# Moving-average taps summed by halving additions, with loads, weight splits and tables placed elsewhere

### Which function is being tuned?

```python
def moving_average(x, delta, alpha, beta, gamma, omega):      # x: (16, 512, 128), 16 states
    p, a = sigmoid(delta), sigmoid(alpha)
    kernel = p * beta * exp(arange(512) * log(1 - p * a))      # (128, 16, 512)
    k = einsum('dnl,dn->dl', kernel, gamma * sqrt(1 / 16))     # the taps, summed over the states
    return causal_convolution(x, k) + x * omega                # by rfft / irfft of length 1024

def layer(x, ...):                                             # 2 layers, 8 heads of 64, window 64
    q, k, v = split(shift_token(x) @ wqkv, 3)                  # second half of the channels moved by one token
    q, k = rotary_xpos(l2norm(q) * q_scale, l2norm(k) * k_scale)
    x = x + local_attention(q, k, v) @ wo                      # own and previous window, causal
    h = layernorm(shift_token(x)) * ln_g + ln_b
    a, g = split(h @ w1 + b1, 2)                               # hidden 341
    return x + (a * gelu(g)) @ w2 + b2

x = x + moving_average(layernorm(x), ...)
x = x + both_layers(layernorm(x))
```

### What does the change do?

The sum over 16 states becomes four halving additions per tile of 128 taps. The parameters are loaded before x, and the other loads change their order; `scl` gets its own buffer and `xs` takes the place of state 0 of `taps`. The sum of the bias terms on TensorE (`shift_bias`) moves ahead of the first tap transposes, and its VectorE part becomes two additions instead of twelve. On GpSimd the first table is made before the QKV split, the second after all the other splits. The ORDER lists are also changed: apart from a rotation, in which a lag grows by one for names now at the front of a slot, the real moves are `mlp_in` ahead of `shift_in` on SyncE, `project_out` ahead of `project_qk` on TensorE, and `add_attention` ahead of `rotate_q` and `conv_own` ahead of `normalise_out` on VectorE.

```diff
-SP_ORDER = [("shift_in", 0), ("store", 8), ("mlp_in", 5), ("shift_v", 2)]
-PE_ORDER = [("values", 4), ("mlp_up", 6), ("score", 2), ("transpose_out", 4), ("transpose_in", 0), ("conv_back", 1),
-            ("transpose_p", 3), ("project_qk", 0), ("project_out", 4), ("project_v", 0), ("mlp_down", 6),
-            ("transpose_qk", 1), ("mlp_transpose", 5)]
+SP_ORDER = [("mlp_in", 5), ("shift_in", 0), ("store", 8), ("shift_v", 2)]
+PE_ORDER = [("conv_back", 2), ("transpose_p", 4), ("project_out", 5), ("project_qk", 1), ("project_v", 1),
+            ("mlp_down", 7), ("transpose_qk", 2), ("mlp_transpose", 6), ("values", 4), ("mlp_up", 6), ("score", 2),
+            ("transpose_out", 4), ("transpose_in", 0)]
...
-DVE_ORDER = [("rotate_q", 3), ("mlp_mean", 8), ("add_attention", 7), ("conv_mean", 4), ("rotate_k", 3),
...
+DVE_ORDER = [("conv_before", 3), ("add_attention", 7), ("rotate_q", 3), ("mlp_mean", 8), ("conv_mean", 4),
...
-POOL_ORDER = [("scale_k", 1), ("mlp_rstd", 5), ("norm_z", 1), ("mlp_norm", 5), ("add_q", 0), ("add_k", 0),
-              ("mlp_bias", 5), ("norms", 0), ("rstd_z", 0)]
+POOL_ORDER = [("rstd_z", 88), ("scale_k", 88), ("mlp_rstd", 92), ("weights_low", 0), ("mlp_norm", 92),
+              ("norm_z", 88), ("add_q", 87), ("mlp_bias", 92), ("add_k", 87), ("norms", 87)]
...
+            sp.dma_start(par[:, :, :], T["par"]).then_inc(par_in, 16)
             load_x(0)
-            sp.dma_start(par[:, :, :], T["par"]).then_inc(par_in, 16)
...
@@ PE prologue
             transform_y(0)
-            for tile in range(2):
-                transpose_taps(tile)
-                transform_taps(tile)
+            shift_bias()
+            issued["shift_bias"] += 1
+            transpose_taps(0)
+            transform_taps(0)
+            transform_taps(1)
             transform_y(1)
             transform_back(0)
-            for tile in range(2, 4):
-                transpose_taps(tile)
-            for tile in range(2, 4):
-                transform_taps(tile)
-            shift_bias()
-            issued["shift_bias"] += 1
+            transpose_taps(1)
+            transform_taps(2)
+            transform_taps(3)
@@ ACT prologue
-            wqkv_high(0)
             need(act, grown, 8)
...
             for n in range(STATES):
                 grow_act(8, n)
-                if n == 1:
-                    copy_taps(0)
-                if n == 7:
-                    copy_taps(1)
...
+            wqkv_high(0)
+            act.wait_ge(lb_mm, 1)
             for l in range(LAYERS):
                 w1_high(l)
+            copy_taps()
             wqkv_high(1)
@@ DVE sum_taps
-                last = nc.vector.tensor_reduce(kernel_taps[:, cols], taps[:, :, cols].rearrange("p n t -> p t n"), AX.X, ALU.add)
+                partial, left = taps[:, :, cols], STATES
+                while left > 1:
+                    left //= 2
+                    target = kernel_taps[:, cols].unsqueeze(1) if left == 1 else partial_taps[:, left:2 * left, :]
+                    last = nc.vector.tensor_tensor(target, partial[:, 0:left, :], partial[:, left:2 * left, :], ALU.add)
+                    if left > 1 or tile == 0:
+                        added["count"] += 1
+                        last.then_inc(halved, 1)
+                        need(dve, halved, added["count"])
+                    partial = target
@@ DVE prologue
-            stats_y(0)
-
             dve.wait_ge(gate_done, 1)
...
-            pair_mean(0, 0)
-            stats_y(1)
+            stats_y(0)
             dve.wait_ge(par_done, 1)
             for j in range(DOUBLINGS - 1):
-                if j == 2:
-                    pair_mean(1, 0)
                 grow(j, STATES if j < 7 else DVE_GROWS)
                 next_power(j)
+                if j == 1:
+                    stats_y(1)
                 if j == 3:
-                    stats_y(2)
+                    pair_mean(0, 0)
+                if j == 4:
+                    pair_mean(1, 0)
             sum_taps(0)
+            stats_y(2)
+            sum_taps(1)
             pair_mean(2, 0)
             stats_y(3)
-            sum_taps(1)
-            pair_mean(3, 0)
...
+            copy_taps()
+            pair_mean(3, 0)
+            shift_biases()
             copy_spectrum()
             multiply(0, 0)
             need(dve, product_done, 1)
             combine(image[:, 0]).then_inc(combined, 1)
             sum_taps(2)
+            add_span(0)
             sum_taps(3)
-            add_span(0)
             for i in range(2):
                 pair_mean(i, 1)
-            shift_biases()
@@ POOL prologue
+            tables(0)
+            need(pool, combined, 1)
             for part in range(3):
                 wqkv_low(0, part)
-            for l in range(LAYERS):
-                tables(l)
             for i in range(2):
                 pair_rstd(i, 1)
+            need(pool, summed, FTILES)
+            pool.memset(xs[0:1, 0, DH:D], 0.0).then_inc(pad_done, 1)
+            for i in range(2):
                 pair_norm(i, 1)
-            for l in range(LAYERS):
-                w1_low(l)
-            for part in range(3):
-                wqkv_low(1, part)
+
+            def weights_low(m, b, l, r):
+
+                if m < LAYERS:
+                    w1_low(m)
+                elif m == LAYERS:
+                    for part in range(3):
+                        wqkv_low(1, part)
+                elif m == LAYERS + 1:
+                    tables(1)
```

More of the change, by code:

```diff
@@ L47 @@
 ROWS = WINDOW + 1
-SP_ORDER = [("shift_in", 0), ("store", 8), ("mlp_in", 5), ("shift_v", 2)]
-PE_ORDER = [("values", 4), ("mlp_up", 6), ("score", 2), ("transpose_out", 4), ("transpose_in", 0), ("conv_back", 1),
-            ("transpose_p", 3), ("project_qk", 0), ("project_out", 4), ("project_v", 0), ("mlp_down", 6),
-            ("transpose_qk", 1), ("mlp_transpose", 5)]
-ACT_ORDER = [("softmax_exp", 3), ("copy_v", 1), ("square", 1), ("mlp_high", 6), ("copy_qkt", 2), ("mlp_gelu", 6),
-             ("input_high", 0), ("copy_out", 4), ("copy_p_low", 3)]
-DVE_ORDER = [("rotate_q", 3), ("mlp_mean", 8), ("add_attention", 7), ("conv_mean", 4), ("rotate_k", 3),
-             ("mlp_add", 9), ("mlp_low", 8), ("sum_squares", 3), ("normalise_out", 6), ("mlp_hidden", 8),
-             ("maxima", 4), ("conv_own", 0), ("input_low", 2), ("conv_add", 3), ("mlp_stats", 7), ("copy_p_high", 5),
-             ("conv_kernel", 0), ("conv_before", 2)]
-POOL_ORDER = [("scale_k", 1), ("mlp_rstd", 5), ("norm_z", 1), ("mlp_norm", 5), ("add_q", 0), ("add_k", 0),
-              ("mlp_bias", 5), ("norms", 0), ("rstd_z", 0)]
+SP_ORDER = [("mlp_in", 5), ("shift_in", 0), ("store", 8), ("shift_v", 2)]
+PE_ORDER = [("conv_back", 2), ("transpose_p", 4), ("project_out", 5), ("project_qk", 1), ("project_v", 1),
+            ("mlp_down", 7), ("transpose_qk", 2), ("mlp_transpose", 6), ("values", 4), ("mlp_up", 6), ("score", 2),
+            ("transpose_out", 4), ("transpose_in", 0)]
+ACT_ORDER = [("copy_p_low", 4), ("softmax_exp", 3), ("copy_v", 1), ("square", 1), ("mlp_high", 6), ("copy_qkt", 2),
+             ("mlp_gelu", 6), ("input_high", 0), ("copy_out", 4)]
+DVE_ORDER = [("conv_before", 3), ("add_attention", 7), ("rotate_q", 3), ("mlp_mean", 8), ("conv_mean", 4),
+             ("rotate_k", 3), ("mlp_add", 9), ("mlp_low", 8), ("sum_squares", 3), ("conv_own", 0),
+             ("normalise_out", 6), ("mlp_hidden", 8), ("maxima", 4), ("conv_kernel", 0), ("input_low", 2),
+             ("conv_add", 3), ("mlp_stats", 7), ("copy_p_high", 5)]
+POOL_ORDER = [("rstd_z", 88), ("scale_k", 88), ("mlp_rstd", 92), ("weights_low", 0), ("mlp_norm", 92),
+              ("norm_z", 88), ("add_q", 87), ("mlp_bias", 92), ("add_k", 87), ("norms", 87)]
 SLOTS = TOTAL + max(lag for order in (SP_ORDER, PE_ORDER, ACT_ORDER, DVE_ORDER, POOL_ORDER) for _, lag in order)
@@ L121, in build_program @@
         xa = sb("xa", [P, NBLK, D])
-        xs = sb("xs", [P, BLKS, D])
+        xs = taps[:, 0, :].rearrange("p (b d) -> p b d", b=BLKS)
         hT = sb("hT", [P, 2, 2, P], F32R)
@@ L128, in build_program @@
         t2 = sb("t2", [P, 2, 2 * INNER])
-        scl = t1[:, 1, 0:LAYERS * 4 * DH].rearrange("p (l n) -> p l n", l=LAYERS)
+        scl = sb("scl", [P, LAYERS, 4 * DH])
         qk = sb("qk", [P, 2, 2 * INNER])
@@ L139, in build_program @@
         tapsT = sq[:, 0:FTILES * P].rearrange("p (a d) -> p a d", a=FTILES)
+        partial_taps = qk[:, :, :].rearrange("p a n -> p (a n)").rearrange("p (n t) -> p n t", n=STATES)
         kernel_taps = sq[:, FTILES * P:2 * FTILES * P]
@@ L184, in build_program @@
         wave_in, back_in, grown, grown_act, summed = (sem(n) for n in ("wave_in", "back_in", "grown", "grown_act", "summed"))
+        halved = sem("halved")
         taps_mm, taps_copied, spec_mm, spec_copied = (sem(n) for n in ("taps_mm", "taps_copied", "spec_mm", "spec_copied"))
@@ L239, in load_x @@
                 sp.dma_start(x1[:, rows, :], x_d[:, rows, :]).then_inc(x_in[c], 16)
```

(64 more changed lines are left out.)

### What does the profiler show before the change?

The page is one execution under the profiler, slowest core; times in us unless marked ns, Lnnn a source line. Parts: engine busy times, 40 slices in busy tenths (PEclk is TensorE's granted clock), DMA queues, the critical chain, the costliest instruction groups (busy, mean ns, idle before and its releaser), DMA issues. The chain is left out here.

```text
span 305.7 us, 5918 instructions; the slowest of 8 cores (301.8 to 305.7 us)
## 1 busy us (share of the span) xinstructions
PE 225.9 (74%) x2058; PEld 182.9 (60%) x2058; DVE 191.7 (63%) x408; ACT 158.0 (52%) x339; POOL 155.1 (51%) x148
## 2 busy tenths in 40 slices
PE   6728472865779888997799599859977997849255
PEld 2527361643568676776677478748756776748144
DVE  3885988984577777765666457576737765433121
ACT  2085006126574668676566558665865668724010
POOL 3228427589755767644936493655448463020020
PEclk9766796697787999999699969998997999986755
DMA  4990000003201002002100300130011021000100
GB/s 110 317 309 21 0 2 17 0 0 75 50 23 23 3 16 64 2 18 53 37 2 21 69 0 2 37 70 2 9 43 39 1 72 36 13 23 2 34 0 17
DMA packets 17340, 12.51 MB, mean 41 GB/s; under 512 B 10486, under 2 KB 14496, under 8 KB 17312
## 3 DMA queue, kind: packets, MB, share of 16 engines
q1 hardware_dynamic: 17312, 12.14, 15.3%
HBM read 5.79 MB, written 0.52 MB: 21 GB/s over the span
## 5 line engine op out<-in xcount | busy, mean ns | idle before, releaser
L1090 POOL TENSOR_TENSOR rn<-ss,minus_half 128x16 f32<-128x16 f32 x16 | 46.6, 2910 | 17.2 <-DVE ss L914 16.5
L688 ACT ACTIVATE pS<-p_s,nbias,rn 128x128 f32<-128x128 f32 x128 | 46.3, 472 | 0.1
L1071 POOL TENSOR_TENSOR qk<-t 128x512 f32<-128x512 f32 x16 | 20.4, 1275 | 31.6 <-DVE t L893 31.6
L325 PE MATMUL p_qk<-wqkv,hT 128*128 128x512 f32 x96 | 29.2, 443 | 8.2 <-DVE hT L882 8.0
L499 PE MATMUL p_qk<-Vs,pT 128*64 128x65 f32 x256 | 21.9, 250 | 11.3 <-ACT sq L654 11.3
L1097 POOL TENSOR_TENSOR mrs<-mrs,minus_half 128x2 f32<-128x2 f32 x8 | 5.6, 702 | 47.1 <-DVE mrs L964 47.0
L499 PEld LDWEIGHTS p_qk<-Vs,pT 128*64 128x64 f32 x256 | 19.8, 163 | 14.8 <-issue 14.7
L918 DVE TENSOR_REDUCE nmax<-p_s 128x8 f32<-128x1024 f32 x16 | 19.6, 1225 | 13.0 <-PE p_s L479 13.0
L325 PEld LDWEIGHTS p_qk<-wqkv,hT 128*128 128x128 f32 x96 | 18.5, 207 | 14.9 <-DVE hT L882 11.5
L912 DVE TENSOR_REDUCE ss<-sq 128x16 f32<-128x1024 f32 x16 | 19.5, 1217 | 10.5 <-ACT sq L654 10.5
L889 DVE TENSOR_TENSOR t<-p_qk,tab 128x512 f32<-128x512 f32 x32 | 22.0, 687 | 4.8 <-PE p_qk L325 4.5
(11 more groups left out here) (115 smaller groups left out, 545.2 us busy)
## 6 DMA issues: line engine op xcount, KB each, us to landing
Vs<-V SPq DMA_DIRECT2D x28, 130.0 KB, 2.4
t<-in_wqkv_dram SPq DMA_DIRECT2D x1, 768.0 KB, 10.9
hidden<-in_wqkv_dram SPq DMA_DIRECT2D x1, 768.0 KB, 6.4
outs<-in_w_dram SPq DMA_DIRECT2D x2, 341.0 KB, 8.8
x<-in_x_dram SPq DMA_DIRECT2D x4, 128.0 KB, 5.2
wave<-in_wave_dram SPq DMA_DIRECT2D x1, 512.0 KB, 6.0
back<-in_back_dram SPq DMA_DIRECT2D x1, 512.0 KB, 6.6
tab<-in_rope_dram SPq DMA_DIRECT2D x1, 512.0 KB, 11.2
```

The lines of the kernel that those rows point to most:

```text
L325: last = nc.tensor.matmul(out, weights(a), moving(b), start=(k == 0), stop=(k == 2))
L688: last = nc.scalar.activation(pS[:, m % 2, j, :], p_s[:, j * P:(j + 1) * P], ACT.Exp, bias=nbias[:, m % 2, j:j + 1], scale=rn[:, m % 2, h: ...
L1071: nc.gpsimd.tensor_tensor(qk[:, m % 2, 0:INNER], t1[:, m % 2, 0:INNER], t2[:, m % 2, 0:INNER], ALU.add).then_inc(q_added, 1)
L1090: nc.gpsimd.tensor_tensor(rn[:, m % 2, :], ss[:, m % 2, :], minus_half[:, :], ALU.pow).then_inc(rn_done, 1)
```

### How fast was the old version?

| | before |
|---|---|
| time, median of 3 runs | 306.77 us (305.85 to 311.38) |
| profiled execution, its time / its span | 307.46 us / 305.7 us |
| spans of the 8 cores | 301.8 to 305.7 us |
| busy PE / DVE / ACT / POOL | 225.9 / 191.7 / 158.0 / 155.1 us |
| granted TensorE clock, mean | 0.858 |

### What was predicted before the run?

Bound by one VectorE chain until the first block enters the layers, about 54 us in, then TensorE's sixteen blocks. 306.8 - 3.6 - 3.5 - 1.5 + 2.5 = 300.7 us; predicted 300.5 us, between 295.5 and 305 us.

### What happened to the run time?

Faster: a run takes 4.5% less time than it did.

The changed kernel takes 293.74 us (293.42 to 295.75, 4 runs) against 306.31 us of the kernel before beside it. The ratio is 0.9551, 95% interval [0.9436, 0.9666]: faster by 4.5%, where the forecast was 300.5 us. A fifth run of it on record took 289.83 us. In some executions all cores of a die run at a lower clock; the ratios leave those out, the medians and ranges of times beside them don't.

What follows compares the result with a forecast made beforehand.

Steps and rivals of the forecast that it cites:

- so I count zero: SyncE's new order: the MLP copy's wait goes, but the next block's input queues behind four slow transfers; net zero.
- TensorE's sixteen blocks keeping their time: After the prologue TensorE works through sixteen blocks, whose time was expected to stay the same.
- the undisturbed tap sum: Prologue, VectorE: a tree sum estimated at 2.7 us against about 3.6 us before; four sums give back 3.6 us.
- the combining additions: Prologue, VectorE: 2.09 and 2.82 us beside GpSimd's table work, against 0.71 us without it; 3.5 us gained.
- the collision at the third sum: Prologue: the query, key and value weight split now lies beside the third tap sum; 2.5 us charged.
- the earlier parameters: Prologue: parameters loaded first and no third pair of statistics inside the doublings give about 1.5 us.
- the end moves by the same amount: The first input's split, at 53.58 us, comes about 6 us earlier, and the kernel's end moves equally.
- The strongest case against: Queueing stalls the input transpose 2.5 us in each of five slots, 12.5 us against 6 gained; kernel takes 313 us.

### Why was the prediction wrong?

**Where the gain came from.** The kernel is 4.5% faster, 293.74 us. The main cause is that SyncE now issues the copy for an MLP (`mlp_in`) ahead of the input of a second-layer block (`shift_in`), which waits for the previous MLP: that breaks a loop, and the four MLP periods between MLP 0 and MLP 4 take 96.8 us instead of 112.8, by medians over the cores. With SyncE's old order alone put back they took 112.4 us again and the kernel 302.85. The new prologue with the old orders of SyncE, TensorE, ScalarE and VectorE took 302.47 us, a gain of 1.9%. The rest, 8 to 9 us (302.47 to 293.74 us; by the two ratios 8.0), comes from the new orders of the block steps, and in the kernel's time only from SyncE's move together with those on TensorE and VectorE: SyncE's alone on the new prologue gave 302.38 us, the other two without it 302.85.

**The step that failed: "so I count zero" for SyncE's order, with TensorE's sixteen blocks keeping their time.** The prediction saw that the MLP copy would no longer wait behind `shift_in`, and set that off against the next block's input now queueing behind the copy. The row behind it was read rightly, attention addition at 159.93, copy at 164.81. What was missed is that this wait closed a loop: an MLP's addition released `shift_in`, the copy for the next MLP was issued behind it, and that MLP's addition came about 26 us later, so that a period was one whole MLP latency plus 2.6 us, 28.4 us in all. The copy's wait can't be set off once against another item; it decides whether one MLP can start ahead of the previous one's end. With the change it does, and the period is 24.3 us although the latency is 27.4. Nor did TensorE's blocks keep their time: on core 0, for the same 962 products of the four periods, it was busy 84.5 us at a granted clock of 1.00, where it had been busy 93.3 us at 0.91.

**The terms that the forecast left out.** The moves of `project_out` ahead of `project_qk` and of `add_attention` ahead of `rotate_q` weren't priced. With SyncE's old order they are worth nothing (302.85 against 302.47 us). Once `mlp_in` stands first, everything behind it on SyncE waits for the attention addition, the next block's input included. With TensorE's and VectorE's old orders TensorE waited 1.6 to 2.6 us for that input in each of the four periods, 8.3 us together on the median core, the clock of the stretch was 0.95 to 0.98, and the kernel took 302.38 us. With the moves the four waits sum to 3.3 us and the clock is 1.00 on all eight cores. VectorE's move without TensorE's does harm: with TensorE's old order alone put back, VectorE waited 2.04 us for the product on core 0, and the kernel took 306.69 to 315.08 us.

**The prologue: the total was near, in part by luck.** Six microseconds were forecast, 300.7 us. Alone, the new prologue had a ratio of 0.9812 [0.9686, 0.9939], by 306.8 us that is 301.0, with an interval of 2 to 10 us of gain. Priced well were the undisturbed tap sum, 2.66 us (2.7 estimated), the combining additions, 0.69 and 0.68 (0.71 each), and the collision at the third sum, 2.8 us (2.5).

The first input was split 6.8 us earlier (6 forecast), but the time was not gained in the places forecast. By the first combining addition the first two tap sums and the earlier parameters were to give 3.3 us, and 1.7 came, by medians over the cores: on core 0 VectorE was done with the second sum 4.7 us earlier (19.01 instead of 23.70), but soon after it waited 3.67 us for TensorE (2.94 before), which now works through the bias products (2.64 us, from 17.64) ahead of the tap transposes. From there to the split of the first input 2.8 us were forecast, and 5.1 came. What the sum had left out lies there: on core 0 the kernel before waits 1.69 us for GpSimd's `ln_rs` and 0.64 for TensorE ahead of twelve bias additions of 0.87 us, and the changed kernel has none of that between its fourth tap sum and the products.

The assumption that the end moves by the same amount didn't quite hold either: more is lost until MLP 0 (in the kernel with SyncE's old order 81.6 us instead of 78.5 from the split to the addition of MLP 0). GpSimd's splits and second table now lie beside the additions of the first block, and one of these took 2.85 us on core 0 against 0.68 before.

**The strongest case against.** It was that the queueing stalls the input transpose by 2.5 us in each of five slots, 12.5 us, and the kernel takes 313 us. The stall exists and had the right size: in the kernel before with SyncE's move alone it was 3.56, 1.69, 2.19, 1.66 and 2.31 us on core 0, 11.4 us; in the changed kernel 2.00, 0.58, 0.95, 0.42 and 0.99, 4.9 us. It was set against 6 us of prologue only, not against the opened loop. It goes with the small effect of SyncE's move alone in the kernel before, a ratio of 0.997: 9.5 us won between MLP 0 and MLP 4, 4.8 us lost ahead of MLP 0, and the slowest core, which is the metric, gains less than the median one (in six runs 301.9 to 306.2 us slowest, 298.6 to 300.4 median; the kernel before 304.6 to 307.8 and 302.8 to 304.5).

**What is open.** Why cores of one execution spread more with SyncE's move (284.7 to 291.7 us in the changed kernel, 301.8 to 305.7 before) was not isolated. It doesn't arise between MLP 0 and MLP 4, where all eight cores of the changed kernel take 96.3 to 97.3 us; it lies ahead of that (the addition of MLP 0 at 130.1 to 135.5 us) and behind it (57.0 to 60.0 us from MLP 4 to the end). Slower cores go with a lower mean clock (0.874 for the slowest, 0.902 for one of the fastest); which causes which is not shown. The core with the 8.82 us block was the slowest of its execution, but with the block taken away the kernel took 294.95 us. Why SyncE's move wins 10 us between MLP 0 and MLP 4 on the new prologue and nothing on the slowest core's time is known only in part: MLP 0 comes 5.6 us later with it.

### What carries over to other kernels?

When one engine issues all transfers in program order, draw the arrows through its queue as well: a transfer that is ready but stands behind a wait for the previous step's end turns a pipeline into a loop, and the period becomes the latency. Then price such a move together with the ones that make the released data earlier: here SyncE's move was worth nothing in the kernel's time without TensorE's and VectorE's, these nothing without it, and all together 8 to 9 us. Read the gain at marks along the span on all cores, because the slowest core alone hid both a gain of 6 us on the median core and a prologue that was early on seven of eight.

### What did the runs show of the hardware?

A VectorE addition with both inputs in SBUF can be held up by several GpSimd instructions in a row: 8.82 us on one core, from 42.76 us until the last of six back-to-back GpSimd instructions ended at 51.03, where the same addition took 1.5 us on the seven other cores beside the same work. The Trainium skill, page "SBUF — State Buffer", section "Who interferes with whom", says that such a VectorE instruction contends with a GpSimd one that reads SBUF. The Trainium skill, same page, section "Summary: rules for kernel authors", says that the second of them to issue blocks until the first has finished. That the two contend, this trace bears out (0.68 us undisturbed); that the wait ends with one GpSimd instruction it doesn't, and here the measurement decides.

On core 0 of the kernel with TensorE's and VectorE's old orders, a wait of 2.22 us on TensorE was followed by a granted clock of 0.57 over 4 us, one of 2.28 us by 1.00; in the changed kernel one of 0.95 us was followed by 1.00. So the length of one wait doesn't decide it. The Trainium skill, page "TensorE: Matmul & The Clock Gate", section "What's actually happening", says that the gated clock is the default and that activity lifts it; the drop behind the idle 2.22 us agrees with that.
